# Later waits for V tiles, Q evictions ahead of a tile's exponential, early scores inside the third down product

### What does this kernel compute?

```python
# attention on layernorm(x) and the context
Q, K, V = _linear(query, Wq, bq), _linear(key, Wk, bk), _linear(value, Wv, bv)   # split into heads
scores = qk / math.sqrt(dk)
mean_sim = scores.mean(axis=(-2, -1))
max_sim = scores.max(axis=-1).mean(axis=-1)
entropy_proxy = jnp.var(softmax(scores), axis=-1, ddof=1).mean(axis=-1)
log_t = clip(linear(gelu(linear(gelu(linear(feats, w1, b1)), w2, b2)), w3, b3))
attn = softmax(qk / (2.0 * exp(log_t)))
x = x + tanh(g_xattn) * _linear(attn @ V, Wo, bo)
# feed-forward with activations quantised to 8 bits and ternary weights, 512 -> 2048 -> 512
h = gelu(_bitlinear(layernorm(x), w1))
x = x + tanh(g_ffn) * _bitlinear(h, w2)
```

### What does the change do?

TensorE's waits for the V tiles 0 to 2 go from ahead of the Q products to behind the second turn of the feed-forward. ScalarE evicts Q products 0 to 2 ahead of the second of the two exponentials that stood before each. The early scores of part 0 go from ahead of the third down product to its middle.

```diff
@@ ScalarE: Q stage @@
                 for n in range(C):
-                    tiles_a(C + 2 * T + n)
+                    tiles = dense_tiles(i, C + 2 * T + n) if has_a else ()
+                    behind = 1 if has_b and has_p and n < C - 1 else 0
+                    for k in tiles[:len(tiles) - behind]:
+                        late_exp(i, k)
                     if has_p:
                         qk_out(C + n, "Q")
+                    for k in tiles[len(tiles) - behind:]:
+                        late_exp(i, k)
                     for t in range(1, T, 2) if has_b and has_p and n == 1 else ():
                         turned_xq(t)
@@ TensorE: ahead of the Q products @@
                         drained(i, "X", t)
-                        if not first and (t < T - 1 or not has_b):
+                        if not first and not has_b:
                             drained(i, "V", t)
@@ TensorE: down @@
                     for k in range(KC):
-                        if t == T - 1 and k == KC // 2 and has_a:
-                            early(2)
+                        if t >= T - 2 and k == KC // 2 and has_a:
+                            early(0 if t == T - 2 else 2)
@@ TensorE: feed-forward @@
                         turn(t)
-                        if t == 1 and has_p:
-                            drained(i, "V", T - 1)
-                        if t == T - 1 and has_a:
-                            early(0)
+                        for row in range(T) if t == 1 and has_p else ():
+                            drained(i, "V", row)
                         if t > 0:
                             down(t - 1)
```

### Where does the old version spend its time?

How to read it: one execution, slowest core, us unless ns; L and a number is a source line. 1 busy time by engine, 2 the same in 40 slices (tenths; PEclk the granted TensorE clock), 3 DMA queues, 4 the chain that set the end, 5 groups by cost and what they waited for, 6 DMA issues and landing times.

```text
span 1314.8 us, 23630 instructions
## 1 busy us (share of the span) xinstructions
PE 1182.0 (90%) x6684; PEld 439.9 (33%) x6684; DVE 1075.0 (82%) x1969; ACT 945.6 (72%) x1593; POOL 428.4 (33%) x489
## 2 busy tenths in 40 slices
PE   4866599999999989999999989999999999969988
PEld 2322221444134421444124431344214441224234
DVE  7789689887998879887998879887898879984256
ACT  4688599576985689575985769756895769775833
POOL 3138655321452224530353224511354201220120
PEclk9868789999999999999999999999999999979989
DMA  8822211221112221201212221112112210001000
GB/s 310 227 76 65 57 42 50 49 49 57 32 43 49 58 75 50 49 21 54 57 49 49 55 72 37 32 37 66 65 49 49 49 65 1 1 1 61 5 1 32
DMA packets 36061, 73.81 MB, mean 56 GB/s; under 512 B 8145, under 2 KB 8529, under 8 KB 35409
## 3 DMA queue, kind: packets, MB, share of 16 engines
q1 hardware_dynamic: 35920, 72.13, 19.3%
HBM read 38.39 MB, written 8.39 MB: 36 GB/s over the span
## 4 chain that ended last, share of the span: by engine, by line
PE 58%; DVE 20%; issue 8%; ACT 7%; SPq 2%; DMA 1%; DVEq 1%; POOL 0%; ACTq 0%; POOLq 0%
PE b_ps L1531 10%; PE o_ps L1771 6%; DVE stat L1092 6%; DVE nmax L1082 5%; PE b_ps L1563 5%; PE o_ps L1576 5%; PE z_ps L1587 5%; PE a_ps L1557 5%; PE o_ps L1531 5%; PE z_ps L1531 4%; ACT region L883 3%; PE b_ps L1736 2%; PE z_ps L1771 2%; PE b_ps L1747 2%; ACT etile L851 2%
## 5 line engine op out<-in xcount | busy, mean ns | idle before, releaser
L851 ACT ACTIVATE etile<-a_ps,nmax 128x512 f32<-128x512 f32 x512 | 352.0, 702 | 88.6 <-DVE nmax L1082 88.4
L1082 DVE TENSOR_REDUCE nmax<-a_ps 128x1 f32<-128x512 f32 x512 | 345.3, 679 | 60.5 <-PE a_ps L1557 53.6
L883 ACT ACTIVATE region<-b_ps,inv2t 128x512 f32<-128x512 f32 x512 | 335.0, 704 | 55.0 <-PE b_ps L1563 49.8
L1092 DVE BATCH_NORM_STATS2 stat<-etile 128x6 f32<-128x512 f32 x492 | 335.3, 684 | 14.2 <-ACT etile L851 13.9
L1557 PE MATMUL a_ps<-kst,qst 96*128 96x512 f16 x512 | 197.8, 394 | 31.0 <-ACT etile L851 24.9
L1563 PE MATMUL b_ps<-qst,kst 97*128 97x512 f16 x512 | 193.6, 388 | 13.6 <-DVE region L1322 7.7
L1576 PE MATMUL o_ps<-region,vbuf 128*32 128x512 f32 x1024 | 139.3, 608 | 17.7 <-DVE region L1120 7.1
L1587 PE MATMUL z_ps<-region,ones 128*32 128x512 f32 x1024 | 136.2, 604 | 9.3 <-DVE region L1123 9.3
L749 POOL TENSOR_TENSOR region<-region 128x512 f16<-128x512 f32 x64 | 76.0, 1188 | 195.3 <-ACT region L926 193.9
L1563 PEld LDWEIGHTS b_ps<-qst,kst 97*128 97x128 f16 x512 | 49.5, 97 | 256.8 <-ACT region L883 210.1
L652 POOL TENSOR_TENSOR region<-region 128x512 f32<-128x512 f32 x32 | 40.8, 1276 | 255.0 <-DVE region L1130 255.0
(11 more groups left out here) (332 smaller groups left out, 2002.5 us busy)
## 6 DMA issues: line engine op xcount, KB each, us to landing
kst<-region SPq DMA_DIRECT2D x96, 128.0 KB, 2.3
qst<-region SPq DMA_DIRECT2D x84, 128.0 KB, 2.3
xres<-in_x_dram SPq DMA_DIRECT2D x8, 1024.0 KB, 5.3
out_dram<-xres SPq DMA_DIRECT2D x32, 256.0 KB, 2.0
cin<-in_ctxT_dram SPq DMA_DIRECT2D x30, 256.0 KB, 2.8
cin<-in_x_dram SPq DMA_DIRECT2D x28, 256.0 KB, 2.6
kst<-in_f1T_dram SPq DMA_DIRECT2D x2, 1024.0 KB, 12.0
qst<-in_f2T_dram SPq DMA_DIRECT2D x2, 1024.0 KB, 9.2
```

Source lines behind the costliest of these rows:

```text
L851: nc.scalar.activation(etile[:, k % E_SLOTS, :], a_ps[k % A_BANKS][:, :], ACT.Exp, bias=nmax[:, slot_of(n), t:t + 1], scale=1.0, accum_out ...
L883: nc.scalar.activation(probs[:, (s + 1) % 2, g, :], b_ps[g % 2][:, :], ACT.Exp, scale=inv2t[:, slot:slot + 1]).then_inc(b_exp, 1)
L1082: vec.tensor_reduce(nmax[:, slot_of(k // T), k % T:k % T + 1], a_ps[k % A_BANKS][:, :], AX.X, ALU.max, negate=True).then_inc(a_max, 1)
L1092: vec.bn_stats(stat[:, slot_of(k // T) * T + k % T, :], etile[:, k % E_SLOTS, :]).then_inc(a_stat, covered)
```

### How fast was the old version?

| | |
|---|---|
| median of three runs | 1318.41 us |
| profiled execution, its time | 1316.68 us |
| its span | 1314.8 us |
| TensorE busy | 1182.0 us (90%) |
| VectorE busy | 1075.0 us (82%) |
| ScalarE busy | 945.6 us (72%) |
| GpSimd busy | 428.4 us (33%) |

### Did it help?

New time over old: 0.9979, so close to no change.

| | before | after |
|---|---|---|
| median | 1318.81 us (22 runs, 1315.38 to 1320.39) | 1315.91 us (22 runs, 1313.0 to 1319.28) |
| profiled execution, span | 1314.8 us | 1312.6 us |
| TensorE / VectorE / ScalarE busy | 1182.0 / 1075.0 / 945.6 us | 1180.4 / 1073.7 / 944.8 us |

The ratio is 0.9979, 95% interval 0.9971 to 0.9987: 2.8 us faster, 0.2%. The same work is done, so busy times hardly move; what moved is idle time, and it has to be read stage by stage.

The account below looks back on a forecast made before the run. Three limits were taken to alternate: TensorE's V-eviction wait, near-equal VectorE, ScalarE and TensorE in the Q products, and TensorE's wait for the last turned tile. 2.4 - 6.3, about 4 us less, gave 1314.5 us, range 1307 to 1320.

Parts of the forecast that it names:

- the stage of the Q products: Q products of six middle iterations: last Q eviction 0.4 us later instead of 0.8 earlier, 2.4 us more in all.
- The last down stage: Third down product: its first half covers TensorE's wait for the last turned tile, 0.9 us in seven iterations, 6.3 us less.
- 0.2 us for semaphore waits inside the product: Third down product: added waits stand inside it, so only 0.9 us of the 1.1 per iteration was counted as gain.
- the scores stand 0.5 us later: Down stage: early scores come about 0.5 us later than before, but the exponentials still wait for the temperature.
- ends about 0.45 us earlier: Third Q product: ends about 0.45 us earlier, so ScalarE evicts it at 730.7 instead of 731.18.
- TensorE's 0.78 us in front of the Q products: TensorE's wait for the third V eviction: starting 0.78 us earlier; if the Q stage keeps it, time near 1308 us.
- VectorE's clearing of a bank: Third Q product needs the bank that VectorE clears at 727.15 to 727.56, VectorE busy without a gap before.

### Why was the prediction right in its total and off in its terms?

The main cause of the measured 2.8 us: the first scores of the next iteration, made in the middle of the third down product, gain more than the stage of the Q products loses by its reordered evictions. Put in alone, the moved scores made the kernel 7.8 us faster (1310.9 us); the V waits and the Q evictions without them made it 2.7 us slower (1321.4 us). The two add up to 5.1 us less, where together they gave 2.8; the 95% intervals, some 2 us to either side of each of the two, cover that difference. The forecast was 1314.5 us, the time 1315.9 us.

**The last down stage, forecast 0.9 us in each of seven iterations, 6.3 us.** The mechanism was right: before, TensorE stood 1.0 to 1.2 us until VectorE had evicted the last turned tile; now half a down product fills that time. The term was too small: with the moved scores alone, the iterations that don't end in a jump back became 1.41 us shorter (150.05 to 148.64), and in the others TensorE's stretch from the last turn to the last half product became 1.21 us shorter. I had taken off 0.2 us for semaphore waits inside the product; there is no gap in front of the scores (the first starts 1.73 us after the product does, which is eight matmuls of 0.216 us). And a wait counts from the last matmul's end to the next one's start, so 0.16 us, by which matmuls overlap, came on top of it. That the scores stand 0.5 us later cost nothing: the first exponentials that use them start as long after the temperature as before (0.54 us, and 1.27 where the loop turns).

**The loop turn was not in the sum.** After iterations 2 and 4 TensorE goes back to the start of its loop. Behind iteration 4 an idle gap that no engine accounts for grew from 0.61 to 1.59 us, 1.0 of the 1.2 us that the down stage had gained; behind iteration 2 it grew from 0.78 to 1.38 us. With the moved scores alone the gap behind iteration 2 was 1.86 us, and TensorE's granted clock behind it 0.50, against 1.00 before. The gains of the down stage are 9.1 us (three iterations of 1.41 us and four of 1.21), and 7.8 were left in the median; in the traced execution, whose two turns took some 3.0 us each, only 2.8. The Trainium skill, "TensorE: Matmul & The Clock Gate", Part 1, says that the clock has a half-rate state besides the full one and goes by how busy the engine has been; the trace agrees, with 0.50 granted behind the longer gap and 1.92 us for value products that take 1.05.

**The stage of the Q products, forecast a loss of 0.4 us in six iterations, 2.4 us.** Right in sign and in mechanism: one exponential now stands behind the eviction of the third Q product, ScalarE idles 2.24 us in front of that eviction instead of 1.36, VectorE's statistics wait 1.14 us for the exponential, and the last row maximum, the last exponential and the last Q eviction follow. The size was 0.8 us, the last Q eviction's delay (25.69 to 26.48 us after the X tiles' eviction). The step that failed: that the third Q product "ends about 0.45 us earlier". It came 0.17 us earlier, and with 0.17 for 0.45 the same chain gives a loss of 0.7 us. I let the product start when VectorE has cleared the bank; but the wait for the bank stands ahead of the score tile in front of the product, so that 0.22 us tile, and the 0.14 us until TensorE goes on, come behind it. That this exponential is the loss is shown by putting the third Q eviction alone back behind both exponentials: 1310.9 us, 5.0 us faster than the changed kernel by the medians (3.6 by the ratios), with TensorE's wait for VectorE still there.

**TensorE's 0.78 us in front of the Q products, forecast as worth nothing by itself.** Right: with the V waits alone moved the kernel took 1318.3 us, ratio 1.0001. But the reason that I gave, VectorE's clearing of a bank, takes it only together with the Q evictions; alone, it went into TensorE's wait for the second Q eviction, which grew from 0.86 to 1.75 us.

So the total was close by luck: two terms were too small, the gain (6.3 against 9.1 us) and the loss (2.4 against some 5), and a third that was not in the sum, the loop turn, took off some 1.5 us more in the changed kernel's two turns. In the iterations without a turn, 1.41 us less with the moved scores alone and 0.86 more with the other parts alone is 0.55 less, and the changed kernel has 0.45 less (150.05 to 149.60).

### What carries over to other kernels?

Fill a wait of the bottleneck engine with work that depends on nothing late, as half a down product was here; but when a consumer's in-order queue is reordered, ask whether the item moved back is one that a third engine waits for. An eviction put ahead of ready work stalls that work by the whole time that its product still needs. And take a gain at the end of a loop's body only for the iterations that don't jump, until the trace shows what the jump does with it.

### What did the runs show of the hardware?

TensorE's idle gap where its loop turns is not a fixed cost that comes behind the last instruction. Without the moved scores it was 0.61 to 1.05 us, with them 1.17 to 1.86 us; counted from the temperature's exponential the first score behind it started 9.0 to 9.4 us later in the three kernels without and 8.3 to 9.0 us in the three with them, though these had finished the last down product 1.2 us sooner. A second gap of 0.9 to 1.9 us follows some 3 us later. What sets the restart was not tried. One thing fits: in 16 us around the turn behind iteration 4 the kernel before has 4 and 3 packets on its two instruction queues, and 1 and 1 in the same stretch of the iteration ahead of it, which has no turn:

```profile
q8 instruction: 4, 0.07, 1.8%
q14 instruction: 3, 0.02, 0.6%
```

```profile
q8 instruction: 1, 0.02, 0.3%
q14 instruction: 1, 0.01, 0.2%
```

(queue: packets, MB, share of 16 engines; 765 to 781 us and 615 to 631 us.) The Trainium skill, "Runtime: NRT & Kernel Launch", Instruction fetch mechanics, says that a branch taken to code outside the part held at the engine stops it until a DMA has brought that code. The packets agree with that, and so do their times. At all twelve turns of the six traces a packet of 16 KB on q8 ended 1.5 to 1.7 us before the first score behind the turn, and another ended 1.2 to 1.6 us before the first matmul behind the second gap. Counted from the start of the iteration's last turn of hidden rows, the first of them ended after 10.3 to 10.9 us in the kernels without the moved scores and after 9.7 to 10.5 us in those with them, so TensorE, done 1.2 us sooner, mostly waited longer. No run changed the fetch: that these packets end the gaps is argued from the match in time, not shown by a change.
